# Whole-row scans, a four-to-a-partition slot layout, half chunks and Sqrt roots in an RWKV layer with mixture of experts

## The chip, the cores and the metric

One Trainium2 chip, and of it one core. The metric is the device time of one execution in microseconds (us), the median of the timed runs. Engines: PE (TensorE, matmul; PEld is its weight load), DVE (VectorE), ACT (ScalarE), POOL (GpSimd), SP (SyncE, which here only issues DMAs). Each takes its own instructions in order, and they wait for one another by semaphores.

## The reference

The input x is (2, 2048, 128) in fp32, two sequences of 2,048 tokens. First comes an RWKV block, then a norm, then a top-1 mixture of 8 experts with a capacity of 512 tokens each, then a norm:

```python
h = layer_norm(x); hp = shift(h)                      # ln1; hp is h one token back
k, v = mix(h, hp, mix_k) @ w_tk, mix(h, hp, mix_v) @ w_tv
r = sigmoid(mix(h, hp, mix_r) @ w_tr)
y = wkv(time_decay, time_first, k, v)                 # scan over the tokens: running log-max, sums
x1 = x + r * y
h2 = layer_norm(x1); hp2 = shift(h2)
kk = square(relu(mix(h2, hp2, cmix_k) @ w_ck))        # 128 -> 512
x2 = x1 + sigmoid(mix(h2, hp2, cmix_r) @ w_cr) * (kk @ w_cv)
z = layernorm(x + x2)
gates = softmax(z @ wg); idx = argmax(gates)          # 8 experts
loc = cumsum(one_hot(idx)) - 1                        # rank in the expert; >= 512 is dropped
out = gate * (gelu(z_e @ w1[e] + b1[e]) @ w2[e] + b2[e])   # for a dropped token: 0
result = layernorm(z + out)
```

## The kernel before, in words

Tokens are cut into tiles of 128 and chunks of four tiles (512 tokens); eight chunks, four per sequence. A chunk goes through these steps, in the names of the order table: `ln1`, `ln1m`, `n1` (statistics and norm 1), `kmm`, `vmm`, `rmm` (PE: k, v, r), `m1` to `m3` (DVE: the scan of the running maximum `Mx`, L715, and what follows), `s` (the scan of the sum `Sx`, L739), `d1`, `d2`, `bv`, `aa` (the scan of the numerator `Ax`, L770), `df`, `yq`, `yy`, `ry` (the output y), `x1`, `x1s`, `x1m`, `x2d` (residual and norm 2), `ck`, `kk1`, `kk2`, `cr`, `cv` (channel mix; `cv` is 16 matmuls, 32 instructions in the trace, into the one bank `ps_cv`), `p2`, `zz`, `zs`, `zm`, `x3` (norm 3; `zm` on POOL is the reciprocal root, L364 and L365), `lg`, `r0` to `r4`, `rc`, `ri`, `oh` (routing: logits, maximum, index, one-hot, rank by matmuls, slot `sidx`). `r4` on POOL is the scatter: one indirect DMA for each tile, 128 rows of 130 floats into the DRAM tensor `disp`, at slot e * 512 + rank.

The order in which each engine does these steps is written out by hand in the table `ORDER`, one string per engine. Nothing else decides it. A scan over a chunk needs the last value of the chunk before, so `carry` (L698) copies one column into the first column of the chunk's own buffer (L705), or sets it at the start of a sequence (L702). Dummy matmuls (`hot`, L1171, and eleven wide ones at L1178) stand in PE's order; they compute nothing that is used.

SP loads x, weights, fills `disp`, loads w2 (L311); after the last scans w1 (L317) into the tiles that these used, and b2; after the last scatter the dispatched rows of each expert into `er` (L323, x_raw in the trace); and it stores the rows of dropped tokens (L330), which ACT and DVE have scaled (L615, L1028).

Then the experts, 8 of them. PE turns the rows of an expert (`expand`), ACT rounds them to `xhi`, DVE takes the rest `xlo` (L980), and `first` multiplies with w1 in three matmuls of 512 columns for each of four blocks (L1216 to L1218: hi x hi, lo x hi, hi x lo). ACT does the Gelu (L635) and `second` multiplies with w2 (L1193). The results are worked off in units, `UNITS`: experts 0 to 6 whole, expert 7 in two halves. `gated` on DVE adds b2, multiplies with the gate and adds the row (L993, L997), then statistics; `e_rstd` on POOL makes the reciprocal root of a unit, except for the last three (`OWN_RSTD`), for which DVE does it by three Newton steps (`rsqrt`, L847 to L857); `finish` normalizes (L1019), and POOL's `send` scatters 128 rows with each indirect DMA into the output (L453), 32 in all.

## Time and profile before

| | |
|---|---|
| timed runs | 264.37 us median of 3 (260.57 to 265.3) |
| profiled execution | 259.62 us; span 257.9 us, clock 0.968 |
| busy, share of the span | PE 87%, DVE 79%, POOL 68%, ACT 61%, PEld 66% |
| last scatter issued / first expert's rows turned | 175.02 us / 181.04 us |
| last matmul ends / last send starts | 238.0 us / 249.96 us |

The span runs from the first to the last instruction. An engine's share is an average over stages with different limits, so the stages are to be read one by one. A row of the trace gives start and length in us, the engine, the line of the kernel and the operation, written tile <- read tiles; a number in brackets is the idle time of the engine before it and what ended it. One matmul in fp32 is two instructions in the trace.

### The profile page before, as it was taken

The page shows a single profiled execution, that of the slowest core. Times are in us where ns is not written, and L with a number is a line of the kernel's source. Part 1 is how long each engine was busy: PE and PEld are TensorE (multiplying, and loading weights), DVE is VectorE, ACT ScalarE, POOL GpSimd, SP SyncE. Part 2 cuts the span into 40 slices and gives each one's busy share as a digit, 9 for nine tenths or more (in the row PEclk, how much of TensorE's full clock was granted, in tenths as well). Part 3 has the DMA queues.
Part 4 walks back from the last instruction along what each step waited for, and adds up shares of the span by engine and source line. Part 5 has one row for each costly group of instructions (what it writes and reads, how often), then busy time and mean ns, then how long its engine had stood idle before and what let it go on. Part 6 is the DMA issues. An engine that isn't in the chain of part 4 may idle for free.

```text
span 257.9 us, 4453 instructions
## 1 busy us (share of the span) xinstructions
PE 223.4 (87%) x1350; PEld 169.0 (66%) x1350; DVE 203.6 (79%) x735; ACT 156.0 (61%) x265; POOL 175.2 (68%) x236
## 2 busy tenths in 40 slices
PE   5898996999998999999999898799899999997000
PEld 5556554586557676859597768674699999986000
DVE  2989999999999999999997766781257777769830
ACT  2179589978899799975947771248644444433000
POOL 4499973977999577878898877472005687776740
PEclk9999999999999999999999999999999999999755
DMA  6999700000000000101851010013990010010100
GB/s 202 299 202 206 204 0 0 4 1 0 0 0 3 0 1 10 34 0 30 255 180 34 28 47 32 8 38 97 306 269 13 31 40 35 31 40 24 42 31 10
DMA packets 26600, 17.94 MB, mean 70 GB/s; under 512 B 2311, under 2 KB 24347, under 8 KB 26576
## 3 DMA queue, kind: packets, MB, share of 16 engines
q1 hardware_dynamic: 24384, 13.97, 21.7%
q0 software_dynamic: 2048, 3.67, 4.2%
q8 instruction: 11, 0.18, 0.3%
q14 instruction: 13, 0.11, 0.1%
q10 hardware_dynamic: 144, 0.02, 0.1%
HBM read 9.76 MB, written 8.45 MB: 71 GB/s over the span
## 4 chain that ended last, share of the span: by engine, by line
PE 41%; DVE 19%; issue 6%; POOL 4%; ACT 4%; DVEq 0%; POOLq 0%; ACTq 0%
PE ps_cv L1193 6%; PE ps_cv L1133 6%; PE ps_cr L1193 4%; PE ps_h L1178 4%; PE ps_h L1109 3%; PE ps_h L1171 3%; DVE st L650 3%; PE ps_cr L1146 2%; PE ps_tb L1052 2%; POOL xn L383 1%; PE ps_h L1216 1%; PE ps_h L1218 1%; PE ps_h L1217 1%; PE ps_ta L1052 1%; DVE mv L656 1%
## 5 line engine op out<-in xcount | busy, mean ns | idle before, releaser
L432 POOL DMA_INDIRECT disp<-rows,sidx x32 | 35.2, 1099 | 13.0 <-issue 8.3
L365 POOL TENSOR_TENSOR rs<-lnw,mhalf 128x4 f32<-128x4 f32 x30 | 33.2, 1106 | 2.5
L1109 PE MATMUL ps_h<-cx,wck_sb 128*128 128x512 f32 x64 | 30.5, 599 | 1.6 <-DVE cx L828 1.6
L1133 PEld LDWEIGHTS ps_cv<-wcv_sb,kk 128*128 128x128 f32 x256 | 29.4, 192 | 1.8 <-ACT kk L579 0.9
L1133 PE MATMUL ps_cv<-wcv_sb,kk 128*128 128x128 f32 x256 | 30.0, 275 | 0.1
L635 ACT ACTIVATE kk<-ps_h,vcol 128x512 f32<-128x512 f32 x16 | 11.0, 688 | 26.0 <-PE ps_h L1218 25.9
L364 POOL TENSOR_SCALAR lnw<-mv 128x4 f32<-128x4 f32 x30 | 9.1, 304 | 25.2 <-DVE mv L656 23.7
L453 POOL DMA_INDIRECT out_dram<-xn,tid x18 | 18.0, 1000 | 8.9 <-DVE xn L1019 5.0
L576 ACT ACTIVATE kk<-ps_h 128x512 f32<-128x512 f32 x32 | 17.9, 591 | 9.6 <-PE ps_h L1109 9.6
L383 POOL TENSOR_SCALAR x2n<-x,rs,nmr 128x128 f32<-128x128 f32 x32 | 20.5, 652 | 0.9
L383 POOL TENSOR_SCALAR xn<-x_raw,rs,nmr 128x128 f32<-128x128 f32 x28 | 19.6, 712 | 0.8
L1109 PEld LDWEIGHTS ps_h<-cx,wck_sb 128*128 128x128 f32 x64 | 11.1, 190 | 10.9 <-issue 9.7
L453 POOL DMA_INDIRECT out_dram<-x2n,tid x14 | 14.0, 998 | 5.7 <-issue 3.1
L579 ACT ACTIVATE kk<-kk 128x1024 f32<-128x1024 f32 x16 | 16.9, 1057 | 0.5
L1193 PEld LDWEIGHTS ps_cv<-w_sb,kk 128*128 128x128 f32 x144 | 16.7, 192 | 0.8 <-ACT kk L635 0.5
L1193 PE MATMUL ps_cv<-w_sb,kk 128*128 128x128 f32 x144 | 17.0, 276 | 0.1
L1057 PE MATMUL ps_vr<-hT,wm_sb 128*128 128x512 f32 x32 | 16.6, 602 | 0.0
L1171 PEld LDWEIGHTS ps_h<-ident 128*128 128x128 f32 x136 | 15.9, 192 | 1.0 <-issue 1.0
L1171 PE MATMUL ps_h<-ident 128*128 128x128 f32 x136 | 16.5, 276 | 0.0
L1058 PE MATMUL ps_vr<-hT,wm_sb 128*128 128x512 f32 x32 | 16.3, 592 | 0.0
L375 POOL TENSOR_SCALAR nmr<-mv 128x4 f32<-128x4 f32 x15 | 6.0, 399 | 14.0 <-DVE mv L656 13.9
L650 DVE BATCH_NORM_STATS2 st<-z 128x6 f32<-128x128 f32 x64 | 14.0, 279 | 0.4
(180 smaller groups left out, 607.8 us busy)
## 6 DMA issues: line engine op xcount, KB each, us to landing
disp<-fill SPq DMA_DIRECT2D x8, 260.0 KB, 7.4
x_raw<-disp SPq DMA_DIRECT2D x8, 260.0 KB, 5.5
x_raw<-in_x_dram SPq DMA_DIRECT2D x8, 256.0 KB, 5.3
w_sb<-in_w_dram SPq DMA_DIRECT2D x8, 256.0 KB, 5.9
out_dram<-rows SPq DMA_DIRECT2D x8, 256.0 KB, 3.9
EF<-in_w_dram SPq DMA_DIRECT2D x4, 256.0 KB, 3.4
AB<-in_w_dram SPq DMA_DIRECT2D x4, 256.0 KB, 6.5
disp<-rows,sidx POOLq DMA_INDIRECT x32, 2.4
```

Of the source, the lines that this page charges most:

```text
L365: last = g.tensor_tensor(dst, w, mhalf[:, 0:w.shape[1]], ALU.pow)
L383: last = g.tensor_scalar(dst(j), src(j), rs[:, k, p, j:j + 1], nmr[:, k, p, 1, j:j + 1], ALU.mult, ALU.add)
L432: g.indirect_dma_start(out=disp[:, :], out_offset=bass.IndirectOffsetOnAxis(ap=sidx[p][:, j:j + 1], axis=0), in_=rows[:, t0[c] + j, :], in ...
L453: g.indirect_dma_start(out=out_rows, out_offset=bass.IndirectOffsetOnAxis(ap=tid[:, e, j0 + j:j0 + j + 1], axis=0), in_=eo[u % NEO][:, j, ...
L576: a.activation(kk[p][:, f, 0:ntok[c]], ps_h[f % 2][:, 0:ntok[c]], ACT.Relu).then_inc(s("relu"), 1)
L579: a.activation(both, both, ACT.Square).then_inc(s("kka"), 1)
L650: last = v.bn_stats(st[k][i % 2][:, j, :], src(j))
L1057: t_.matmul(dst[:, 0:ntok[c]], wm_sb[:, r, 0, :], hT[c % 2][:, 1:ntok[c] + 1], start=True, stop=False)
L1109: t_.matmul(ps_h[f % 2][:, 0:ntok[c]], wck_sb[:, f * P:(f + 1) * P], cx[c % 2][:, 0:ntok[c]], start=True, stop=True).then_inc(s("hmm"), 1)
L1133: last = t_.matmul(ps_cv[:, j * C:(j + 1) * C], kk[p][:, f, j * TILE:(j + 1) * TILE], wcv_sb[:, f, :], start=(f == 0), stop=(f == FB - 1))
L1171: t_.matmul(ps_h[0][:, 0:P], ident[:, :], ident[:, :], start=True, stop=True)
L1193: last = t_.matmul([ps_cv, ps_cr][u % 2][:, j * C:(j + 1) * C], kk[p][:, f, t], w2_sb[:, e, f, :], start=(f == 0), stop=(f == FB - 1))
```

## The change

1. **Scans over whole rows.** `Mx`, `Sx` and `Ax` hold a whole sequence (2,048 columns); a chunk's scan writes to its place and takes its initial value from the column before. `carry` and its copies are gone; three memsets stand at the start. `Mx` and `Sx` lie in the tile of w2, so SP loads w2 only after the last scan, behind w1.
2. **Slots lie four to a partition.** Slot s of an expert is partition s // 4, tile s % 4, and no longer partition s % 128.
3. **Chunks 6 and 7 end in halves.** From `cv` on, the steps run over a list `POST` of ten pieces: six whole chunks and four halves of two tiles. The small routing tiles are doubled; the last half has its logits in `ps_k`.
4. **Last units' roots.** Experts 6 and 7 are two units each, ten in all. `RSTD_ON` says who makes the root: POOL for units 0, 1, 3, 4, ACT's Sqrt with a reciprocal on DVE for units 2 and 5 to 9. For expert 7, gate * b2 is added to the rows ahead (`gated_b2`), so that `gated` reads PSUM directly; its units have banks and lanes of their own.
5. **`first`** does hi x hi, lo-w1 x hi, and then hi-w1 x lo of x; the wait for `xlo` stands before the third matmul only for the first block.
6. **New orders** of all four engines, eleven wide dummies become seven, and `hot` of 6 x 6 and 2 x 16 becomes `hot` 36 in eight groups and `keep` 36 in nine. POOL's `xx` could be put on DVE by a switch, but all stay on POOL.

```diff
+POST = [(c, 0, 4) for c in range(6)] + [(c, j, 2) for c in (6, 7) for j in (0, 2)]
+WHOLE = 6
+RSTD_ON = "PPAPPAAAAA"
+STEPS = "r2 g0 f0 r3 g1 f1 r4 g2 f2 r5 g3 f3 r6 g4 f4 r7 g5 f5 b7 g6 g7 f6 f7 g8 f8 g9 f9"
-HOT = [6, 6, 6, 6, 6, 6, 16, 16]
+HOT = [5, 5, 5, 5, 4, 4, 4, 4]
+KEEP = [4, 4, 4, 4, 4, 4, 4, 4, 4]
+WARM = 7
-    disp_t = disp[:, :].rearrange("(e j p) r -> e p j r", p=TILE, j=SPE)
+    disp_t = disp[:, :].rearrange("(e p j) r -> e p j r", p=TILE, j=SPE)
-        Mx = two("Mx", [P, CH + 1])
+        scans = w2_sb[:, :, :, :].rearrange("p e f c -> p (e f c)")
+        Mx, Sx = scans[:, 0:T], scans[:, T:2 * T]
+        Ax = sb("Ax", [P, T])
-        UNITS = [(e, 0, SPE) for e in range(E - 1)] + [(E - 1, 0, SPE // 2), (E - 1, SPE // 2, SPE // 2)]
+        UNITS = [(e, 0, SPE) for e in range(WHOLE)] + [(e, j, SPE // 2) for e in range(WHOLE, E) for j in (0, SPE // 2)]
...
+            def deviation(e):
+                for u in range(NU):
+                    if UNITS[u][0] == e and RSTD_ON[u] == "A":
+                        p, js = lane(u)
+                        act.wait_ge(s("e_mv"), u + 1)
+                        a.activation(lnw[:, 0, p, js], mv1[p][:, js, 1], ACT.Sqrt, bias=eps[:, 0:1]).then_inc(s("e_sd"), 1)
...
+                    if f == FB - 1:
+                        deviation(e - 1)
...
-                first = carry(c, Sx, 1.0, s("s0"))
-                v.tensor_tensor_scan(Sx[p][:, 1:n + 1], EF[p][:, 0, 0:n], EF[p][:, 1, 0:n], first,
+                v.tensor_tensor_scan(scanned(c, Sx), EF[p][:, 0, 0:n], EF[p][:, 1, 0:n], initial(c, Sx, 1.0),
...
+                if RSTD_ON[u] == "A":
+                    dve.wait_ge(s("e_sd"), RSTD_ON[:u + 1].count("A"))
+                    chain(v.reciprocal(rs[:, 0, p, js], lnw[:, 0, p, js]))
...
-                pe.wait_ge(s("e_xlo"), e + 1)
                     t_.matmul(ps_e[f][:, :], w1hi_sb[:, e, cols], xhi[p], start=True, stop=False)
-                    t_.matmul(ps_e[f][:, :], w1hi_sb[:, e, cols], xlo[p], start=False, stop=False)
-                    t_.matmul(ps_e[f][:, :], w1lo_sb[:, e, cols], xhi[p], start=False, stop=True).then_inc(s("e_h"), 1)
+                    t_.matmul(ps_e[f][:, :], w1lo_sb[:, e, cols], xhi[p], start=False, stop=False)
+                    if f == lo:
+                        pe.wait_ge(s("e_xlo"), e + 1)
+                    t_.matmul(ps_e[f][:, :], w1hi_sb[:, e, cols], xlo[p], start=False, stop=True).then_inc(s("e_h"), 1)
```

Of `ORDER` one line, POOL's end, before and after (`zm` a root, `r4` a scatter; numbers are chunks before and pieces after):

```diff
-    zm:6 r4:5 zm:7 r4:6 r4:7
+    zm:6 zm:7 r4:5 zm:8 zm:9 r4:6 r4:7 r4:8 r4:9
```

Now the instructions as they stand. First POOL at the end of routing before, from the normalization of chunk 7 for norm 2 on (L364 and L365 are a root, the DMAs are scatters of one tile each):

```order
L383 TENSOR_SCALAR x2n<-x,rs,nmr 128x128 x4
L432 DMA disp<-rows,sidx 4096x130 x8
L364 TENSOR_SCALAR lnw<-mv 128x4
L365 TENSOR_TENSOR rs<-lnw,mhalf 128x4
L432 DMA disp<-rows,sidx 4096x130 x4
L364 TENSOR_SCALAR lnw<-mv 128x4
L365 TENSOR_TENSOR rs<-lnw,mhalf 128x4
L432 DMA disp<-rows,sidx 4096x130 x8
```

And the same place after (L412 and L413 are the root):

```order
L431 TENSOR_SCALAR x2n<-x,rs,nmr 128x128 x4
L482 DMA disp<-rows,sidx 4096x130 x8
L412 TENSOR_SCALAR lnw<-mv 128x2
L413 TENSOR_TENSOR rs<-lnw,mhalf 128x2
L412 TENSOR_SCALAR lnw<-mv 128x2
L413 TENSOR_TENSOR rs<-lnw,mhalf 128x2
L482 DMA disp<-rows,sidx 4096x130 x4
L412 TENSOR_SCALAR lnw<-mv 128x2
L413 TENSOR_TENSOR rs<-lnw,mhalf 128x2
L412 TENSOR_SCALAR lnw<-mv 128x2
L413 TENSOR_TENSOR rs<-lnw,mhalf 128x2
L482 DMA disp<-rows,sidx 4096x130 x8
```

Two roots have become four, and both that belong to the last scatters stand ahead of all eight of these. PE in the same place before, from the last logits on (L1157 to L1161 the ranks, L1171 and L1178 dummies, L1052 the turning of an expert's rows):

```order
L1146 MATMUL ps_cr<-wg_sb,x3T 128x8 x4
L1157 MATMUL ps_cr<-oh,tri 128x32
L1158 MATMUL ps_cr<-ohs,ones 128x32
L1161 MATMUL ps_cr<-oh,ones 128x24
L1161 MATMUL ps_cr<-oh,ones 128x16
L1161 MATMUL ps_cr<-oh,ones 128x8
L1171 MATMUL ps_h<-ident 128x128 x16
L1178 MATMUL ps_h<-wck_sb,ident 128x512 x11
L1052 MATMUL ps_ta<-ident,x_raw 128x128 x4
```

And after, from the turning of the last half's rows on (L1298 and L1305 dummies):

```order
L1171 MATMUL ps_tb<-ident,rows 128x128 x2
L1268 MATMUL ps_cr<-wg_sb,x3T 128x8 x2
L1268 MATMUL ps_k<-wg_sb,x3T 128x8 x2
L1298 MATMUL ps_h<-ident 128x128 x4
L1280 MATMUL ps_cr<-oh,tri 128x16
L1281 MATMUL ps_cr<-ohs,ones 128x16
L1284 MATMUL ps_cr<-oh,ones 128x8
L1280 MATMUL ps_k<-oh,tri 128x16
L1281 MATMUL ps_k<-ohs,ones 128x16
L1284 MATMUL ps_k<-oh,ones 128x8
L1298 MATMUL ps_h<-ident 128x128 x24
L1305 MATMUL ps_h<-wck_sb,ident 128x512 x7
```

Behind the last rank there are now 24 short dummies and 7 wide ones, where there were 16 and 11, and four more stand ahead of the ranks. Last, ACT in the last two experts after (L708 Gelu, L698 Sqrt of a unit's variances, L715 a Sqrt on nothing); before, there were only the Gelus:

```order
L708 ACTIVATE kk<-ps_vr,vcol 128x512
L698 ACT_TABLE_LOAD
L698 ACTIVATE lnw<-mv,eps 128x4
L708 ACT_TABLE_LOAD
L708 ACTIVATE kk<-ps_h,vcol 128x512 x2
L708 ACTIVATE kk<-ps_k,vcol 128x512
L708 ACTIVATE kk<-ps_vr,vcol 128x512
L698 ACT_TABLE_LOAD
L698 ACTIVATE lnw<-mv,eps 128x2 x2
L715 ACTIVATE x3T<-zero 128x1
L698 ACTIVATE lnw<-mv,eps 128x2 x2
```

Table loads now stand between Gelus, and one follows the last Gelu.

## Rows read from the trace of the kernel before

**Rows 1.** Busy time by stretch: stretch, its length, busy us (x instructions) per engine, clock, DMA share, GB/s.
```profile
36.00:123.50 87.50, 84.17 (x476) 59.06 (x475) 87.30 (x254) 76.17 (x123) 69.07 (x92) 1.00 0.03 7
123.50:161.10 37.60, 35.35 (x255) 28.27 (x254) 29.55 (x136) 23.66 (x42) 31.07 (x40) 1.00 0.31 97
```

**Rows 2.** Timeline of DVE at one scan: start, duration, line, operation, out<-in.
```profile
37.20 0.14 DVE L705 COPY Mx<-Mx 128x1 f32<-128x1 f32 x1
37.26 1.27 DVE L715 TENSOR_TENSOR_SCAN Mx<-vcol,Mx,ps_k 128x512 f32<-128x512 f32 x1
```

**Rows 3.** Timeline of DVE at the first scan; in brackets idle time before and its releaser.
```profile
12.18 1.22 DVE L715 TENSOR_TENSOR_SCAN Mx<-vcol,ps_k 128x512 f32<-128x512 f32 x1 [0.34 <-PE ps_k L1058]
```

**Rows 4.** Timeline of POOL at the end of routing; first root of chunk 6, last eight scatters.
```profile
154.36 0.19 POOL L364 TENSOR_SCALAR lnw<-mv 128x4 f32<-128x4 f32 x1
154.64 1.04 POOL L365 TENSOR_TENSOR rs<-lnw,mhalf 128x4 f32<-128x4 f32 x1
...
165.99 1.07 POOL L432 DMA_INDIRECT disp<-rows,sidx  x1 [3.15 <-DVE sidx L968]
...
175.02 0.97 POOL L432 DMA_INDIRECT disp<-rows,sidx  x1 [0.30 <-issue]
```

**Rows 5.** Chain of waits up to the first expert: start, us, engine, tile, line.
```profile
167.92 3.68 PE ps_h L1171 x32
171.60 9.44 PE ps_h L1178 x22
181.04 0.45 PE ps_ta L1052 x4
...
181.52 0.61 ACT xhi L625
...
183.68 0.24 PE ps_h L1218
```

**Rows 6.** SP's issue of the dispatched rows, its landing, and that of w1 (second).
```profile
177.28 6.03 SPq L323 DMA_DIRECT2D x_raw<-disp  x8
...
DMA to landing us min/median/max: 2.9/5.5/6.1
...
DMA to landing us min/median/max: 2.9/6.0/6.8
```

**Rows 7.** ACT: a table switch, the scaling of dropped rows, the last Gelu, Gelu waits.
```profile
18.80 1.28 ACT L531 ACT_TABLE_LOAD   x1
20.09 0.60 ACT L531 ACTIVATE THR<-ps_vr 128x512 f32<-128x512 f32 x1
...
172.40 7.12 ACT L615 ACTIVATE rows<-rows,dsc 128x128 f32<-128x128 f32 x24 [3.21 <-DVE dsc L854]
...
233.44 0.69 ACT L635 ACTIVATE kk<-ps_vr,vcol 128x512 f32<-128x512 f32 x1
...
L635 ACT ACTIVATE kk<-ps_h,vcol 128x512 f32<-128x512 f32 x16 | 11.0, 688 | 26.0 <-PE ps_h L1218 25.9
```

**Rows 8.** Timeline of the last experts: PE's last matmuls, then DVE.
```profile
236.06 1.95 PE L1193 MATMUL ps_cv<-w_sb,kk 128*128 128x128 f32 x16
...
237.03 1.11 DVE L1019 TENSOR_SCALAR x2n<-z,mv,rs 128x128 f32<-128x128 f32 x4
...
239.97 0.17 DVE L1006 TENSOR_SCALAR lnw<-mv 128x2 f32<-128x2 f32 x1
...
242.37 0.60 DVE L1019 TENSOR_SCALAR x2n<-z,mv,rs 128x128 f32<-128x128 f32 x2
```

**Rows 9.** Timeline of POOL: the send after the last whole unit, and the last send.
```profile
238.94 1.03 POOL L453 DMA_INDIRECT out_dram<-x2n,tid  x1 [1.96 <-DVE x2n L1019]
...
249.96 0.97 POOL L453 DMA_INDIRECT out_dram<-xn,tid  x1 [0.30 <-issue]
```

**Rows 10.** All scatters of POOL (ns min/median/max), and the longest in the timeline.
```profile
L432 POOL DMA_INDIRECT disp<-rows,sidx x32: 966/973/2221, 99.8 to 175.0; - x32
...
101.75 2.22 POOL L432 DMA_INDIRECT disp<-rows,sidx  x1 [0.30 <-issue]
```

617 lines of the change are left out of this document (346 added, 271 removed), and 2 rows, old and new, of tables (place, stages).

## The prediction

> **What bounds the kernel now.** I read the page first, for the stages: the attention and routing part runs to about 176 us, the experts to 238, a tail without TensorE to the end. Then busy time by stretch [rows 1]. From 36 to 123.5 us DVE is busy 87.30 of 87.50 us: it is the bound, and only less DVE work shortens this stretch. From 123.5 to 161.1 DVE has gaps; PE (35.35 of 37.60) and POOL (31.07, the rest the 0.30 us between indirect DMAs) take over. The granted clock is 1.00 in both. Third, the timeline of POOL and the chain of waits at the end of routing [rows 4, 5]: after the last scatters, PE runs dummy matmuls (3.68 and 9.44 us) up to 181.04, and it is these, not the load of the dispatched rows, that the first expert waits for: that load is issued at 177.28 and the quickest one lands 2.9 us later, at 180.2 [rows 6]. Last, the experts' end: PE stops at 238.0 [rows 8], and then DVE walks two half units with a Newton iteration each, and POOL sends the last two tiles behind it, the last one at 249.96 [rows 9]. What follows that send (7 us) has no part in the change.
>
> The sum is made on the profiled execution: 259.62 us, span 257.9.
>
> **The change part by part.**
>
> *Scans over whole rows.* Eighteen 1-column copies of a carry leave DVE (three scans, six chunks that don't start a row), and six memsets become three. A copy lasts 0.14 us, but the scan behind it starts only 0.06 us after it [rows 2]: the gain lies between 18 x 0.06 = 1.1 us and 18 x 0.14 = 2.5. I take 1.1, since the starts show what the queue lost. The scans keep their length. At the start, chunk 0 is normalized ahead of chunk 1's statistics; the first scan waited 0.34 us for PE [rows 3], and that can vanish; I take 0.4. DVE being saturated behind it, both shift the rest: **1.5 us**. The other new orders move work within full queues; I cost them at nothing, with 2 us to either side. What covers them is that DVE's queue is never empty: if one moved step met a wait, all of DVE would be late by it, and PE, which has 2.25 us of slack in 37.6 [rows 1], soon after.
>
> *Loads of w2 move behind those of w1* (their tile now holds two scans). They are issued from about 127 us instead of 17. A load of 512 stretches takes SP 0.75 us to issue (6.03 / 8 [rows 6]); at twice that the eight are through at 139, land before 150, and nobody reads w2 before 181. Cost nothing; the cover is 30 us. What else is queued on SP behind them is the load of the dispatched rows, after 175.
>
> *Chunks 6 and 7 in halves.* POOL has now four reciprocal roots where it had two. One costs 0.28 + 1.04 us and 0.06 between [rows 4], and the same for two columns as for four, as it is fixed cost: 1.4 us each, so 2.8 more. Before, POOL waited 3.15 us for the slots of chunk 6 before its last eight scatters, up to 165.99 [rows 4], so its last root ended at 162.84. In its new queue the last root ends at 162.84 + 2.8 less some 0.6 us of waits that fall away, 165.0, and the eight scatters follow at once (the halves of chunk 6 are routed by then): last issue at 165.1 + 7 x 1.29 = 174.1 instead of 175.02, **0.9 us** sooner, and 2.4 with the shift. This gain is not cashed, for PE's queue is behind it. From the last root of routing (162.84) to the last rank matmul (167.92 [rows 5]) there were 5.1 us. A half needs less for each step (some 1.5 us over normalizing, transposes, copy, logits), but the other half's small operations and four dummy matmuls now stand between (0.92 us and about 0.6), so I keep 5.1: 170.1. Behind come 24 short dummies at 0.23 (3.68 us / 16) and 7 long ones at 0.86 (9.44 / 11), 11.5 us (each of these matmuls is two instructions in the trace): PE is free at 181.6, less the shift of 1.5: 180.1 instead of 181.04. **0.9 us**. The load is there by then: scatter end 175.1 + 1.3 + 2.9, less 1.5, is 177.8. So is ACT, whose 7.12 us of scaling dropped rows, done at 179.52 before [rows 7], starts some 3 us after the last slot and ends near 180.1.
>
> *Slots four to a partition.* The load becomes 128 stretches of 2,080 B for each expert instead of 512 of 520 B. The w1 loads of the kernel before have this form already (128 stretches of 2,048 B): they land 2.9 to 6.8 us after issue, the dispatched rows' 2.9 to 6.1 [rows 6]. I take 0; at best it shortens what PE's dummies cover anyway.
>
> *First expert: low half of x multiplied last.* Before, the copy (181.52, 0.61 us) was followed by DVE's subtraction, and only then came three matmuls, the last ending at 183.92 [rows 5]: 1.79 us, of which the subtraction and its waits are 0.85 and the matmuls 0.94. Now two of these run while DVE makes xlo, so the gain is between 0.4 and 0.7; I take **0.6 us**, two thirds of the matmuls. Later experts find xlo ready and gain nothing.
>
> *End of the experts.* Units 2 and 5 to 9 get their root from ACT's Sqrt and a reciprocal on DVE. That switches ACT's table: five loads more. In the middle ACT waits some 3.7 us per expert for PE before its second Gelu (25.9 us over seven experts [rows 7]), so two loads (2.6 us) are hidden there; without that cover they would stop PE for as long. At the end they are not. The last Gelu ends at 233.44 + 0.69 = 234.13; a table load takes 1.28 us and the next activation starts 1.29 us after it began [rows 7]; the root of 2 columns is between 0 and the 0.61 us of a 512-column copy, I take 0.2: 235.65. DVE's reciprocal (0.2, like any tiny operation there) and two normalizations (0.60) [rows 8] end at 236.5; a send starts 0.8 us behind one (237.03 + 1.11 = 238.14, and 238.94 [rows 8, 9]): 237.3. From there POOL has eight sends, 1.29 us apart like the scatters (165.99 to 175.02 for eight [rows 4]): the last starts at 246.3, against 249.96. The later units keep ahead of it: unit 8's products are there at 236.06, and products with statistics 1.5 (238.14 to 239.97, less a bias addition of 0.34 that is gone), root and reciprocal 0.4, normalizing 0.6 bring it, behind unit 7 (237.3), to 239.9, while POOL reaches it at 242.4. Gone are three Newton chains of 2.4 us (239.97 to 242.37 [rows 8]); but only 3.7 us are gained, since POOL's queue is late next. **3.7 us**.
>
> The Trainium skill ("ScalarE: Activation LUTs", What ACT_TABLE_LOAD costs) speaks against this part: a switch costs about 1.28 us of load and 1.38 us of draining, 2.66 in all. The rows have 1.28 us and no drain behind it [rows 7]; by that rule the sum's last term would be an estimated 2.3 us instead of 3.7.
>
> **Sum:** 0.9 (with the shift in it) + 0.6 + 3.7 = 5.2 us: 259.62 becomes 254.4.
>
> **Rivals.**
> *More upstream.* The copies cost their full 0.14 us (1.4 more), and the new orders of DVE and PE take out waits that I priced at nothing (2 us; for PE the normalized chunk 7 is now turned ahead of chunk 5's logits): shift 4.9, sum 8.6: 251.0. For it: PE's wait on rows and slots in 137 to 161. Against: DVE has no idle time before 123.5.
> *Tail only.* A moved step eats the shift, and PE's fill ends at 181 or later; xlo's and the end's gain stay, 4.3 us, or with a drain at each switch 2.9: 255.3 to 256.7. For it: 11.5 us of dummies behind the last rank against 13.1 before, while the last rank itself comes later. Against: nothing in the rows but the count.
> *Slower.* The 2 MB of w2 now travel while POOL, without slack, issues the scatters of chunks 2 to 4. A scatter took 0.97 us in the median but up to 2.22 [rows 10]. If the twelve took 2.22, POOL and what hangs on it would be 15 us late: 259.6 - 5.2 + 15 = 269.4. It decides for slower from nine such scatters (9 x 1.25 = 11 us). Against it: the one of 2.22 us began at 101.75 [rows 10], in a stretch in which DMA moved 7 GB/s [rows 1], so traffic is not what stretched it. No row here has a scatter in the midst of loads.
>
> **How the numbers follow.** Forecast, changes of 3 to 7.5 us: 0.48, of which 0.30 over the mark of 2% (5.2 us, about what a measurement of this kernel can tell from no change). More upstream: 0.22, faster. Tail only: 0.22, same. Slower: 0.08. So faster 0.52, same 0.40, slower 0.08. The three timed runs of before (260.57, 264.37, 265.3) lie 1 to 5.7 us above the profiled execution, so a median may lie higher by the same; I add 1.6 us, nearer to the low end, as the lowest agrees with the profile: 256.0. Low end: the upstream case, 251.0, less 1 us: 250. High end: tail only, 256.7, with nearly the full offset of the median, 4.8: 261.5. Outside lie the slower case and part of the others.
>
> **What would show it.** Right: POOL without a gap from the last roots to the last scatter; PE's long dummies ending near 180 with DVE's xlo subtraction finished inside the first expert's matmuls; an ACT table load right behind the last Gelu and a Sqrt at its end; first of the last eight sends some 0.8 us after the normalization that follows, then one each 1.29 us; the last send near 3.7 us sooner after the first expert's start than before. Wrong: DVE idle before 123 us for more than a few tenths; a PE gap at the first expert; scatters over 1.3 us between 125 and 150; a wait of PE for a Gelu between experts; or the last sends spaced wider than 1.29 us, which would mean that DVE or ACT, not POOL, sets the end.

## The result, and the profile after

The changed kernel takes 259.16 us in the median of 20 runs (255.86 to 262.93), the kernel before 264.10 (258.39 to 265.30): ratio 0.989, interval 0.984 to 0.994. That is faster, but by less than 2%. The ratio is taken over those executions of each kernel that lie within 1.5% of its fastest one, and here lies nearer to 1 than that of the two medians, 0.981. On the profile's scale 259.62 us became 255.93 (span 254.2): 3.7 us less, where the sum said 5.2 and named 254.4.

By stretch, of the changed kernel (stretch, length, busy us and instructions of PE, weight loads, DVE, ACT, POOL, then clock, DMA share, GB/s), against [rows 1]:

```profile
36.00:123.50 87.50, 84.86 (x472) 58.77 (x471) 87.08 (x241) 76.14 (x122) 73.54 (x92) 1.00 0.03 8
123.50:161.10 37.60, 35.12 (x240) 27.84 (x238) 28.38 (x133) 22.77 (x41) 30.21 (x41) 0.95 0.52 150
```

DVE is as full as before up to 123.5 us. New in the second line are the loads of w2 (150 GB/s) and a clock of 0.95. Where that comes from, by the microsecond:

```profile
142.00:143.00 1.00, 0.58 (x5) 0.35 (x5) 0.83 (x5) 0.38 (x2) 1.00 (x3) 1.00 0.06 16
143.00:144.00 1.00, 0.22 (x1) 0.23 (x2) 0.97 (x4) 0.95 (x4) 0.83 (x2) 0.68 0.00 0
144.00:145.00 1.00, 1.00 (x10) 0.94 (x9) 0.46 (x2) 0.07 (x1) 1.00 (x1) 0.50 0.00 0
...
146.00:147.00 1.00, 1.00 (x8) 1.00 (x7) 0.50 (x1) 0.46 (x1) 0.69 (x2) 0.62 0.03 8
```

PE was busy 0.80 of the first 2 us, and then runs at 0.50, which is 1.2 instead of 2.4 GHz, for some 3 us. The kernel before has 1.00 there.

POOL between 126 us and the last scatter, first of the kernel before (start, duration; in brackets idle time and what ended it), then of the changed one:

```profile
128.31 2.25 POOL L383 TENSOR_SCALAR x2n<-x,rs,nmr 128x128 f32<-128x128 f32 x4
...
133.35 1.07 POOL L432 DMA_INDIRECT disp<-rows,sidx  x1 [0.16 <-issue]
...
141.56 1.75 POOL L383 TENSOR_SCALAR x2n<-x,rs,nmr 128x128 f32<-128x128 f32 x4
143.48 1.07 POOL L432 DMA_INDIRECT disp<-rows,sidx  x1 [0.17 <-issue]
```

```profile
126.23 2.60 POOL L431 TENSOR_SCALAR x2n<-x,rs,nmr 128x128 f32<-128x128 f32 x4
...
132.41 1.46 POOL L482 DMA_INDIRECT disp<-rows,sidx  x1 [0.87 <-DVE sidx L1074]
...
135.47 1.35 POOL L482 DMA_INDIRECT disp<-rows,sidx  x1 [0.30 <-issue]
...
141.42 2.30 POOL L431 TENSOR_SCALAR x2n<-x,rs,nmr 128x128 f32<-128x128 f32 x4
143.90 1.41 POOL L482 DMA_INDIRECT disp<-rows,sidx  x1 [0.17 <-issue]
...
154.90 0.26 POOL L412 TENSOR_SCALAR lnw<-mv 128x2 f32<-128x2 f32 x1 [0.37 <-DVE mv L739]
...
165.20 1.06 POOL L482 DMA_INDIRECT disp<-rows,sidx  x1 [0.17 <-issue]
...
174.48 0.97 POOL L482 DMA_INDIRECT disp<-rows,sidx  x1 [0.31 <-issue]
```

DVE beside the first of these scatters:

```profile
132.25 0.68 DVE L941 TENSOR_TENSOR w1lo_sb<-EF,w1hi_sb 128x512 fp32r<-128x512 f32 x1
```

The lead over the kernel before is 2.08 us at chunk 6's normalization (128.31 - 126.23), more than the 1.5 of the sum; 0.94 at the next scatter, after a wait of 0.87 us for its slots; -0.42 at the scatter at 143.90, after scatters of 1.46 and 1.35 us and a normalization of 2.30 instead of 1.75; -0.54 at chunk 6's first root (154.90 against 154.36 in [rows 4]). Then POOL's 3.15 us wait for slots falls away [rows 4], two more roots are paid, and the last scatter is 0.54 us sooner, not 2.4.

The end of routing, of the changed kernel (PE's last rank, short and long dummies, the first transposes; SP's load; DVE's last slots; ACT), against [rows 5 to 7]:

```profile
169.79 0.18 PE L1280 MATMUL ps_k<-oh,tri 128*128 128x16 bf16 x1 [1.04 <-DVE oh L1046]
...
169.88 5.60 PE L1298 MATMUL ps_h<-ident 128*128 128x128 f32 x48
175.33 6.17 PE L1305 MATMUL ps_h<-wck_sb,ident 128*128 128x512 f32 x14
181.34 0.60 PE L1171 MATMUL ps_ta<-ident,x_raw 128*128 128x128 f32 x4
```

```profile
171.50 0.16 DVE L1074 SCALAR_TENSOR_TENSOR sidx<-slot,pen 128x2 uint32<-128x2 f32 x1 [0.77 <-DMA disp<-rows,sidx]
...
175.05 7.12 ACT L680 ACTIVATE rows<-rows,dsc 128x128 f32<-128x128 f32 x24 [5.00 <-DVE dsc L959]
182.07 0.57 ACT L690 ACTIVATE xhi<-ps_ta 128x512 fp32r<-128x512 f32 x1
...
183.96 0.69 ACT L708 ACTIVATE kk<-ps_h,vcol 128x512 f32<-128x512 f32 x1 [0.83 <-PE ps_h L1346]
```

PE is free at 181.34 (0.3 us later than 181.04 before), ACT at 182.07, where its copy of x's high half follows without a gap (181.52 before). The first Gelu starts at 183.96; in the kernel before it was 183.95. So all of the 3.7 us come after that. The end of the experts, against [rows 7 to 9]:

```profile
234.07 1.28 ACT L698 ACT_TABLE_LOAD   x1
235.37 0.48 ACT L698 ACTIVATE lnw<-mv,eps 128x2 f32<-128x2 f32 x2
```

```profile
235.90 0.60 DVE L1143 TENSOR_SCALAR x2n<-z,mv,rs 128x128 f32<-128x128 f32 x2
...
237.30 0.97 POOL L503 DMA_INDIRECT out_dram<-x2n,tid  x1 [1.26 <-DVE x2n L1143]
...
246.22 0.97 POOL L503 DMA_INDIRECT out_dram<-xn,tid  x1 [0.30 <-issue]
```

The first of the last eight sends starts at 237.30, the last at 246.22, 3.74 us before 249.96 [rows 9].

### The profile page after: what moved, and what is told of

It is laid out like the page before. It is cut to its first block and busy times, and to the rows that moved or that the text cites. A ratio compares the mean times of both kernels' runs of the same rounds, so it can differ in the third digit from the quotient of the medians.

```text
span 254.2 us, 4483 instructions
## 1 busy us (share of the span) xinstructions
PE 223.3 (88%) x1352; PEld 170.3 (67%) x1352; DVE 198.7 (78%) x720; ACT 166.0 (65%) x281; POOL 175.7 (69%) x236
## 3 DMA queue, kind: packets, MB, share of 16 engines
q0 software_dynamic: 2048, 3.67, 4.5%
## 5 line engine op out<-in xcount | busy, mean ns | idle before, releaser
L413 POOL TENSOR_TENSOR rs<-lnw,mhalf 128x4 f32<-128x4 f32 (+1 forms) x30 | 31.2, 1039 | 2.5
L1252 PE MATMUL ps_cv<-wcv_sb,kk 128*128 128x128 f32 x256 | 31.4, 281 | 0.0
L412 POOL TENSOR_SCALAR lnw<-mv 128x4 f32<-128x4 f32 (+1 forms) x30 | 7.6, 254 | 26.8 <-DVE mv L739 25.2
L503 POOL DMA_INDIRECT out_dram<-xn,tid x20 | 19.8, 988 | 8.5 <-issue 4.5
L431 POOL TENSOR_SCALAR x2n<-x,rs,nmr 128x128 f32<-128x128 f32 x32 | 24.2, 766 | 0.9
L708 ACT ACTIVATE kk<-ps_h,vcol 128x512 f32<-128x512 f32 x16 | 11.0, 688 | 20.2 <-PE ps_h L1346 19.8
L503 POOL DMA_INDIRECT out_dram<-x2n,tid x12 | 11.9, 994 | 5.1 <-DVE x2n L1143 2.5
L1320 PEld LDWEIGHTS ps_cv<-w_sb,kk 128*128 128x128 f32 x112 | 13.0, 192 | 0.8 <-ACT kk L708 0.5
L542 ACT ACTIVATE hT<-ps_ta,vcol 128x512 f32<-128x512 f32 x8 | 6.2, 774 | 11.2 <-PE ps_ta L1171 11.2
L1320 PE MATMUL ps_cv<-w_sb,kk 128*128 128x128 f32 x112 | 13.2, 276 | 0.1
L1320 PEld LDWEIGHTS ps_cr<-w_sb,kk 128*128 128x128 f32 x112 | 13.0, 192 | 0.3
```

The costliest lines, as they stand in the source:

```text
L413: last = g.tensor_tensor(dst, w, mhalf[:, 0:w.shape[1]], ALU.pow)
L431: last = g.tensor_scalar(dst(j), src(j), rs[:, k, p, j:j + 1], nmr[:, k, p, 1, j:j + 1], ALU.mult, ALU.add)
L503: g.indirect_dma_start(out=out_rows, out_offset=bass.IndirectOffsetOnAxis(ap=tid[:, e, j0 + j:j0 + j + 1], axis=0), in_=eo[u % NEO][:, j, ...
L1252: last = t_.matmul(ps_cv[:, j * C:(j + 1) * C], kk[c % 2][:, f, (j0 + j) * TILE:(j0 + j + 1) * TILE], wcv_sb[:, f, :], start=(f == 0), sto ...
L1320: last = t_.matmul(e_bank(u)[:, j * C:(j + 1) * C], kk[p][:, f, t], w2_sb[:, e, f, :], start=(f == 0), stop=(f == FB - 1))
```

## The experiments

All runs have the kernel before beside them on their chip. Its medians there are 262.9 to 263.6 us, where it was 264.1 beside the changed kernel; so when a run's median is held against the changed kernel's 259.16, up to 1.2 us of the difference can be the chip. "Profile" is the profiled execution's time. Positions in two profiles are compared only up to the point at which their clocks part.

### The old end of the experts in the changed kernel

```
-WHOLE = 6                  +WHOLE = 7
-RSTD_ON = "PPAPPAAAAA"     +RSTD_ON = "PPPPPPDDD"      (D: Newton chain on DVE)
-            a.activation(x3T[:, 0:1], zero[:, 0:1], ACT.Sqrt)
-            deviation(E - 1)
```

(The last expert's bias lands in another half of its tile in this kernel; no duration hangs on it.)

> The changed kernel with the end of the experts as it was before (one split expert, roots by POOL and by DVE's Newton chains, the bias of the last expert added after its products, old step order). Theory A, all of the 3.7 us that the profiled execution gained lie in this part and nothing upstream arrives: profile near 259.6 us, ratio to the kernel before 0.998 to 1.004; the first Gelu stays at 184.0 and the last send starts near 250.0. Theory B, the prediction's sum, in which the rest of the change is worth 1.5 us: profile near 258.1, first Gelu near 182.5. If the end were worth only 2.3 us (1.28 of load and 1.38 of draining at the switch), the profile would be 258.2 with the first Gelu at 184.0.

Profile 259.47 us, 3.54 above the changed kernel. Median 260.47 in 12 runs, beside 262.89 for the kernel before; ratio 0.994 (0.989 to 0.999), below the 0.998 to 1.004 of theory A. Up to the first expert nothing differs, and the last send is back where it was:

```profile
182.03 0.57 ACT L690 ACTIVATE xhi<-ps_ta 128x512 fp32r<-128x512 f32 x1
```

```profile
249.81 0.97 POOL L503 DMA_INDIRECT out_dram<-xn,tid  x1 [0.30 <-issue]
```

On the profile's scale theory A holds: the end of the experts is worth 3.6 us (249.81 - 246.22), and the rest nothing. The medians leave half for the rest: held each against its own kernel before, this run is 0.991 and the changed kernel 0.981, so the end is worth some 2.5 us of 4.9 there. Whether the other 2.4 are clock, chip or something upstream that one profile doesn't have is not shown.

### Hardly any traffic of w2

```
-sp.dma_start(w2_sb[:, e, :, :], w2[e].rearrange("(f p) c -> p f c", p=P))
+sp.dma_start(w2_sb[:, e, 0, 0:8], w2[e].rearrange("(f p) c -> p f c", p=P)[:, 0, 0:8])
```

> The changed kernel, but each of the eight loads of w2 brings 8 numbers a partition instead of 512; what the experts multiply is then not w2, and the output is another. Theory A, the traffic of w2 between 126 and 138 us stretches the scatters of chunk 2: the four take 1.07, 0.97, 0.97, 0.97 as before instead of 1.46, 0.99, 1.35, 0.97, the last scatter starts 0.8 us sooner (173.7), and the profile is some 0.8 us shorter (255.1). Theory B, the traffic costs nothing: scatters and the profile as in the changed kernel, 255.9.

With 82 instead of 260 GB/s in 130 to 140 us the scatters of chunk 2 still took 1.46 and 1.35 us. This traffic doesn't stretch them; the theory of the slower rival is out. The profile was not 255.1 or 255.9 but 259.21, which neither theory had (median 258.59 in 4 runs, beside 262.89 for the kernel before). PE's timeline is that of the changed kernel up to 164 us; then the clock fell twice:

```profile
164.00:168.00 4.00, 3.51 (x20) 3.33 (x19) 1.97 (x14) 0.76 (x2) 3.03 (x5) 0.59 0.03 11
...
171.00:175.00 4.00, 3.49 (x19) 3.50 (x20) 2.83 (x21) 0.76 (x2) 2.85 (x4) 0.57 0.10 30
```

The 48 short dummy matmuls took 7.21 us instead of 5.60. That opened the question of the clock.

### A second look at the kernel before

> The kernel before once more, for a profile of another execution. Its timed executions show a mean clock of 0.949 to 0.961 mostly and 263 to 264 us, the profiled one 0.968 and 259.6. Theory clock: this profile shows half-speed stretches somewhere between 120 and 176 us, each behind a stretch in which PE idled, and the time is longer by about what they cost. Theory other: clock 1.00 until 238 and the longer time lies in scatters or loads.

262.92 us, 3.3 more than the first profile of the same kernel. The first profile in 164 to 174 us, then the second:

```profile
164.00:168.00 4.00, 2.12 (x25) 1.79 (x23) 2.24 (x15) 1.65 (x4) 1.71 (x2) 1.00 0.03 11
168.00:174.00 6.00, 6.00 (x38) 4.58 (x38) 4.97 (x28) 2.78 (x8) 4.48 (x6) 1.00 0.10 30
```

```profile
164.00:168.00 4.00, 2.12 (x22) 1.79 (x21) 2.29 (x16) 1.31 (x3) 1.36 (x2) 0.92 0.01 2
168.00:174.00 6.00, 6.00 (x32) 6.00 (x33) 4.47 (x26) 2.77 (x8) 4.56 (x5) 0.50 0.12 35
```

PE was busy 2.12 of 4 us in both. In one execution the clock stays, in the other it is at half for the next 6 us, the short dummies take 6.71 instead of 3.68 us [rows 5], and everything after them is 3 us later. So an idle stretch of PE doesn't always bring the clock down. In the 23 timed executions of the kernel before that stood beside three of the runs below, time goes with the mean clock: 259.9 to 262.3 us at 0.961 to 0.968, 262.5 to 263.4 at 0.955 to 0.958, 263.8 to 265.7 at 0.949 to 0.951.

### Dummies in PE's gaps, at 140 to 144 us and at 161 to 170 us

```
+FILL = [3, 4]
-... kk1:6 cr:6 lg:4 x3:5 x1m:7              +... kk1:6 cr:6 fill:0 lg:4 x3:5 fill:1 x1m:7
second kernel also:
-KEEP = [4, 4, 4, ...]                       +KEEP = [2, 1, 4, 1, 4, 2, 4, 4, 4, ...]
-x3:7 oh:6 lg:7 keep:0 oh:7 x3:8 keep:1 x3:9 lg:8 lg:9 keep:2 oh:8 oh:9 ...
+x3:7 keep:0 oh:6 keep:1 lg:7 keep:2 oh:7 keep:3 x3:8 keep:4 x3:9 lg:8 keep:5 lg:9 keep:6 oh:8 keep:7 oh:9 ...
```

> The changed kernel with seven more dummy matmuls of 128 columns on PE, three in the gap of 0.73 us at 140.3 and four in the gap of 1.19 us at 142.6 us, behind which the clock fell to 0.50 from 143.7 to 146.6. Theory clock, PE's idle time there brings the clock down: no half-speed stretch at 143 to 147, the products of chunk 6 end 1.5 us sooner on PE, POOL loses its wait of 0.37 us at 154.9, profile 255.5; its mean clock rises by 0.006 or more. What falls behind 160 us is untouched, so the median (259.2 for the changed kernel) gains 1 us at most. Theory no clock, the fall comes with or without dummies: the same 0.83 in 140 to 150, profile 255.9 or later.

Seven dummies: median 256.77 us, ratio 0.973 (0.969 to 0.977), profile 255.31. The half-speed stretch is gone:

```profile
143.00:144.00 1.00, 0.76 (x8) 0.57 (x7) 0.97 (x4) 0.94 (x4) 0.82 (x2) 1.00 0.00 0
144.00:145.00 1.00, 1.00 (x15) 0.99 (x14) 0.92 (x7) 0.59 (x1) 1.00 (x1) 1.00 0.00 0
```

From chunk 6's first root on all is 0.6 to 0.7 us sooner (154.30 instead of 154.90, last rank 169.10 instead of 169.79), more than the 0.37 expected: a scatter that took 1.22 us at 146.88, beside a late DVE product with two SBUF inputs, is back at 0.97. Mean clocks of six executions are 0.965 to 0.978; the changed kernel's twenty have 0.936 to 0.970. The median is 2.4 us lower, not 1 at most: 15 of those twenty lie below 0.965 and none of these six, though the gaps behind 160 us are untouched. The other profiles bear out that the dummies matter at this place. Of the seven without them (the changed kernel and six of the runs here), six show the fall between 143 and 147 us; of the seven with them, none does (in the run with whole chunks it falls at 147, behind another gap). The exception is the run with the copies put back: the fall does not come every time. Why the clock also fell less behind 160 us in these six is not shown.

> The same seven, and ten more dummies in the gaps of PE between the small steps of routing chunk 7, from 161 to 170 us (0.64, 0.36, 0.29, 0.53 and 1.04 us idle); in two other executions of this timeline the clock fell there twice, from 164.9 to 168 and from 171.8 to 175, and the profile was 2.5 to 3.3 us longer. Theory clock: both falls are gone, the median comes down from 259.2 to the level of the undisturbed executions, 255.5 to 256.5, mean clock 0.970 or more in most executions; ratio to before 0.973. Theory no clock: median 259, clocks spread from 0.94 to 0.97 as before.

Both regions: median 257.45 us, PE busy 9.53 of 10 us in 160 to 170, clock 1.00, executions within 1.3 us of each other (256.48 to 257.75), ratio 0.975 (0.972 to 0.979). None of the four profiles with the second region filled has a fall up to 175 us; of the ten of the changed kernel and its variants without, five have one. But it is not faster than with seven, and its profile is 1.3 us longer. The reason is neither PE nor the clock:

```profile
172.35 0.16 DVE L1075 SCALAR_TENSOR_TENSOR sidx<-slot,pen 128x2 uint32<-128x2 f32 x1 [2.24 <-DMA disp<-rows,sidx]
```

```profile
175.62 7.12 ACT L681 ACTIVATE rows<-rows,dsc 128x128 f32<-128x128 f32 x24 [6.18 <-DVE dsc L960]
182.64 0.57 ACT L691 ACTIVATE xhi<-ps_ta 128x512 fp32r<-128x512 f32 x1
```

The last slots wait until the scatters that read the same slot buffer have landed (two buffers, and the halves use them up twice as often); the wait is 0.75 to 0.77 us in the eight profiles that show it with the gaps behind 160 us unfilled, and 2.24 and 2.20 in the two with both regions filled and two buffers. Why the scatters land later in these two is not shown. The scale for dropped rows, ACT's 24 scalings and x's high half queue behind it.

### The same for the kernel before

```
+if c == NCH - 1:      # behind the transposes: range(3); behind the logits: range(5)
+    for _ in range(3):
+        t_.matmul(ps_h[0][:, 0:P], ident[:, :], ident[:, :], start=True, stop=True)
```

> The kernel before, with eight more dummy matmuls of 128 columns on PE in the gaps of routing chunk 7 (three in the 0.69 us ahead of its logits, five in the 1.19 us ahead of its ranks), behind which the clock was at 0.50 from 167 to 174 us in the second profile of it. Theory clock: that stretch is gone in most executions, PE's fill ends at 181 and not at 184, median 260 to 261 instead of 263, ratio 0.988; then some 3 us of the spread between executions of the kernel before come from it. Theory none: median 263, ratio 1.000.

Median 261.53 us in 12 runs against 263.05; ratio 0.998 (0.994 to 1.003), which by itself shows no difference. Its profile has 1.00 in 164 to 174 us and the dummies 3.82 us, but so had the first profile without the eight, so that by itself shows nothing. The mean clocks do: 0.958 to 0.970 in all twelve, where 14 of the 23 executions beside them lie below 0.958. So the clock theory is borne out by the spread, but not its size: some 1.5 us of the median, half of what was expected. What else lowers the clock in the rest was not seen in a profile.

### The carry copies put back

```
+                if not row0[c]:
+                    v.tensor_copy(old[:, 0:1], Mx[:, col[c]:col[c] + 1])      (so for Sx and Ax)
```

> The changed kernel with 18 one-column copies put back ahead of the scans on DVE (they copy into a spare column, so the scans don't use them). Theory A, the queue loses 0.06 us for each and DVE sets when POOL can begin chunk 2's scatters: everything from 123 us on is 1.1 us later, the scatters of chunk 2 start at 133.5, the profile is 257.0. Theory B, 0.14 us each: 2.5 us later, 258.4. Theory C, what DVE saves before 123 us is absorbed by the waits behind it: the last scatter and the profile stay within 0.3 us of 174.5 and 255.9.

Profile 256.26, median 258.46 in 4 runs, ratio 0.988 (0.979 to 0.996). Against the changed kernel that is only 0.33 more, and looks like theory C. But this execution had no half-speed stretch at 143 us, so the run to compare with is the one with seven dummies, which had none either (255.31). There the difference is 0.95 us and the same all along: chunk 7's residual sum on POOL starts at 131.24 and 130.26, the last rank at 170.10 and 169.10, first with the copies, then with the seven dummies alone:

```profile
170.10 0.18 PE L1287 MATMUL ps_k<-oh,tri 128*128 128x16 bf16 x1 [1.03 <-DVE oh L1053]
```

```profile
169.10 0.18 PE L1281 MATMUL ps_k<-oh,tri 128*128 128x16 bf16 x1 [1.04 <-DVE oh L1047]
```

Theory A: 18 copies cost 1.0 us, and it arrives in full. So POOL's full queue passes on what the copies gave; what is missing at the end was taken by other steps.

### Slots of chunk 2 sooner

```
-r3:2 x1:7 x1s:7 r0:3 r4:2 r1:3          +r3:2 r4:2 x1:7 x1s:7 r0:3 r1:3
```

> The changed kernel with the slots of chunk 2 computed five DVE instructions sooner (ahead of the residual and statistics of chunk 7). Theory A, POOL sets the pace from here to the last scatter: it no longer waits 0.87 us at 131.5, all scatters come 0.8 us sooner, and so do the last slots, ACT's scaling of the dropped rows and the load for the experts: profile near 255.4, as PE's dummy matmuls (7 long ones) take part of it. Theory B, the moved step delays chunk 7's statistics by as much and POOL's root of chunk 7 becomes late instead: no change, 255.9 within 0.3.

Profile 258.39, median 258.50 in 4 runs, ratio 0.984 (0.976 to 0.993), with two falls of the clock behind 163 us, so its end tells nothing. Up to there:

```profile
131.59 1.49 POOL L482 DMA_INDIRECT disp<-rows,sidx  x1 [0.17 <-issue]
...
143.12 1.07 POOL L482 DMA_INDIRECT disp<-rows,sidx  x1 [0.86 <-DVE sidx L1074]
```

The wait of 0.87 us is gone and the scatters begin 0.82 us sooner, but then POOL waits 0.86 us for chunk 3's slots and 1.04 for chunk 4's; 0.55 us were left at the last root. The first scatter is no shorter for being moved, 1.49 us: beside it now runs another DVE product with two SBUF inputs (`cx`, 131.38 to 132.13). Theory A in part.

### DVE's two-input operations away from POOL

```
-ck:6 wl:0 x1m:7 ... r3:3 x3:5 wl:1 r0:4 ... rc:4 wl:2 ri:4 x2d:7 oh:4 wl:3 r2:4
+ck:6 x1m:7 ... r3:3 wl:0 wl:1 x3:5 wl:2 r0:4 ... rc:4 ri:4 x2d:7 oh:4 r2:4 ... zs:6 wl:3 r2:5
(with the seven dummies)
```

> The changed kernel with the seven dummies in PE's gaps at 140 to 144 us, and with four of DVE's subtractions for w1's low half (two inputs of 128x512 in SBUF, 0.68 us each) moved: none beside the scatters at 132.4 and 143.9 and the normalization at 141.4, two into DVE's idle time at 138, where POOL runs reciprocal roots, one into its idle time at 150. Theory port: a two-input operation of DVE on SBUF operands holds POOL up for most of its length; in the changed kernel such ones lie beside the scatters of 1.46, 1.35 and 1.41 us and beside the normalization of 2.30 us (0.97 and 1.75 us where none lies beside them). Then the normalization of chunk 7 takes 1.75 us, the scatter after it 1.0, that at 132.4 about 1.07, the one at 150 some 0.4 us more: last scatter 1.0 us sooner than in the run with the seven dummies alone, profile 254.3 against 255.3. Theory none: durations as before the move, 255.3.

```profile
132.59 1.07 POOL L483 DMA_INDIRECT disp<-rows,sidx  x1 [0.87 <-DVE sidx L1075]
...
138.90 0.54 POOL L424 TENSOR_SCALAR nmr<-mv 128x4 f32<-128x4 f32 x1
...
141.18 1.75 POOL L432 TENSOR_SCALAR x2n<-x,rs,nmr 128x128 f32<-128x128 f32 x4
143.42 1.07 POOL L483 DMA_INDIRECT disp<-rows,sidx  x1 [0.49 <-issue]
```

The durations are as the port theory said: 1.46 became 1.07, 2.30 became 1.75, 1.41 became 1.07, and a small operation of POOL beside which the subtractions now run went from 0.18 to 0.54. Of the gain 0.35 us arrived (profile 254.96 against 255.31; last scatters 0.3 us sooner), where 1.0 was expected. The three scatters and the normalization gave 1.65 us. Back went 0.36 in the small operation, 0.31 in a longer wait at 143 us, and 0.47 in three scatters (1.22, 1.15 and 1.01 us at 146.07, 147.59 and 149.05) that now meet other two-input operations of DVE; and this execution was 0.18 us late at 132 us. Median 256.43 us in 6 runs, against 256.77 with the seven dummies alone; ratio 0.976 (0.971 to 0.981).

### Fewer dummies at the end, and less scaling on ACT

```
-WARM = 7        +WARM = 3
second kernel also: -DROP_ON_DVE = 2     +DROP_ON_DVE = 4
```

> The changed kernel with three long dummy matmuls behind the last rank instead of seven (3.4 us less). Theory A, the prediction's reading, PE's fill decides the first expert: PE is free at 177.9, the transposes wait for the load (issued 176.8, landing from 179.7), and the first Gelu comes 1.0 to 1.5 us sooner, at 182.5 to 183; profile 254.6. Theory B, ACT's scaling of dropped rows, ended at 182.07, decides as much: the transposes come sooner, but the copy of x's high half stays at 182.07, the first Gelu at 183.96, profile 255.9 within 0.2. If the clock falls from idling PE, the profile gets longer than 255.9.

> As the run before, and DVE scales the dropped rows of four chunks instead of two, ACT those of four instead of six. Both theories of the run before then free ACT: 16 of its activations are 4.75 us, from 175.05 to 179.8; DVE's 16 take 3.6 us and end near 178.7. The load decides: transposes near 180.2, first Gelu near 182.4 instead of 183.96, profile 254.4. If it stays at 183.9, it is the load of the dispatched rows that lands late, and neither fill nor scaling.

Both profiles had the clock at half for some 13 and 7 us between 164 and 179 us (258.26 and 255.79 us), so their positions don't decide. In the median of 4 runs each the first is 0.6 us above the changed kernel (259.78; ratio 0.986, 0.981 to 0.990), the second 3.9 below (255.31; 0.964, 0.959 to 0.969). So three dummies were run again with both gap regions filled:

> The changed kernel with dummies in both gap regions and three long dummies at the end of the fill instead of seven, so that the earlier run with three is repeated with an undisturbed clock. Theory A (PE's fill alone decides the first expert): first high-half copy near 180.5, profile 1 us below that with seven (255.5 or less). Theory B (ACT's scaling of dropped rows ends at 181.4 to 182.6 and decides): PE's transposes are done by 180, but the copy starts where ACT ends its 24 scalings, the profile stays at 255.3 to 256.6.

```profile
179.99 1.08 PE L1172 MATMUL ps_ta<-ident,x_raw 128*128 128x128 f32 x4 [2.36 <-DMA x_raw<-disp]
```

```profile
182.80 0.57 ACT L691 ACTIVATE xhi<-ps_ta 128x512 fp32r<-128x512 f32 x1
```

Theory B: PE stops 3.4 us sooner and then waits for the load; x's high half starts at 182.80, when ACT has done its scalings (182.64 with seven dummies). And behind PE's idle 2.36 us the clock is at half: the transposes took 1.08 instead of 0.60 us, the clock is 0.50 in 180 to 186, the profile 257.89 instead of 256.59. Median 258.84 us in 4 runs, ratio 0.986 (0.980 to 0.992).

### All of the end's limits at once, and the version with everything

```
-sidx = two("sidx", [P, TPC], U32)        +sidx = [sb(f"sidx{i}", [P, TPC], U32) for i in range(4)]
-if q >= 2: dve.wait_ge(scat[q - 2], ...) +if q >= 4: dve.wait_ge(scat[q - 4], ...)
with both gap regions filled, WARM = 3, DROP_ON_DVE = 4
```

> The same, and four slot buffers instead of two, so that the last slots don't wait for scatters issued three to five scatters before to land (0.77 us in the changed kernel, 2.24 us in the run with dummies in both gaps), and half of the dropped rows scaled by DVE. Last slots at 169.9, scale ready at 173.5, ACT's 16 scalings done at 178.3, PE's fill done at 177.5; what is left is the load of the dispatched rows, issued at 176.1, whose first part lands at 179 to 180. First Gelu near 181.9 instead of 183.25 to 184.5, profile 253.9 or less, and no spread between executions from the slots' wait.

```profile
173.56 4.78 ACT L681 ACTIVATE rows<-rows,dsc 128x128 f32<-128x128 f32 x16 [4.09 <-DVE dsc L960]
...
181.70 1.39 ACT L709 ACTIVATE kk<-ps_h,vcol 128x512 f32<-128x512 f32 x2 [0.70 <-PE ps_h L1353]
```

The first Gelu starts at 181.70, 2.3 us sooner than in the changed kernel. ACT is done with its scalings at 178.3, and its copy of x's high half then waits 1.44 us for PE's transposes, that is for the load. PE idles 1.63 us ahead of these, and here the clock stays at 1.00. Median 253.66 us, ratio 0.967 (0.963 to 0.972), five of six executions within 0.3 us.

> Everything that helped, together: dummies in both gap regions, four slot buffers, three long dummies at the end, DVE scales four chunks' dropped rows, w1's subtractions moved away from POOL, slots of chunk 2 computed ahead of chunk 7's residual. If the lead that DVE has at 126 us (2.1 us over the kernel before) now travels through POOL (no wait of 0.87 us at 131.5, no scatter over 1.1 us up to 145), the last scatter starts near 172.5 instead of 173.9 in the run without the last two, and the profile is 252.5 with a median of 252.7. If the next wait takes it (slots of chunks 3 and 4, PE's products of chunk 6), it stays at 253.6.

Median 253.08 us in 6 runs (252.85 to 254.33), ratio 0.968 (0.961 to 0.974): the lowest median here, 6 us below the changed kernel's and 10 below that of the kernel before on its chip. Against the run before it, on another chip, the last two moves gave 0.6 us, not 1.2, and the two ratios, 0.967 and 0.968, don't tell them apart. Its profile is one of its two longest executions (254.33): DVE and POOL run 1.3 us late from the start, and from chunk 6's normalization (127.61) on it is 0.6 us shorter. The wait of 0.87 us is gone there too, but the scatter behind it takes 1.49 us beside `cx`, where none over 1.1 was expected.

### Chunks 6 and 7 whole

```
-POST = [(c, 0, 4) for c in range(6)] + [(c, j, 2) for c in (6, 7) for j in (0, 2)]
+POST = [(c, 0, 4) for c in range(8)]          (each step where its second half stood; seven dummies)
```

> The changed kernel with the seven dummies in the gaps at 140 to 144 us, but chunks 6 and 7 ended and routed whole, as before (each whole step stands where the second half's stood). The prediction gave the halves 0.9 us at the last scatter and at PE: the last scatter would then start 0.9 us later than 173.8 (the run with the seven dummies alone), POOL would wait some 3 us for the slots of chunk 6 after its last root, and the profile would be 256.2 instead of 255.3. If two roots fewer on POOL (2.2 us) are worth more than what the halves overlap, it is not slower: 255.3 or less.

Median 260.88 us in 12 runs, ratio 0.992 (0.987 to 0.996), 4.1 us above the same kernel with halves. In its profile (259.48 us):

```profile
158.81 0.19 POOL L382 TENSOR_SCALAR lnw<-mv 128x4 f32<-128x4 f32 x1 [4.66 <-DVE mv L709]
```

POOL waits 4.66 us for chunk 6's statistics ahead of its root and 2.42 for its slots, since PE now makes the products of chunk 6 behind the hidden layer of chunk 7. PE is busy 1.25 of the 2 us from 146, and the clock falls there and twice more; mean clocks are 0.940 to 0.970. So in this order whole chunks cost 4.1 us; part of it is clock, part the late place of chunk 6. That the halves are worth more than the 0.9 us of the sum is not shown by it, as the order was not made anew for whole chunks.

## Why the prediction missed its size

**The carries: right.** 18 copies at 0.06 us, 1.1 us; measured 1.0, up to the end.

**The start: not gained.** The first scan starts at 11.94 instead of 12.18, 0.24 of the 0.4 us taken. But chunk 1's statistics now stand behind the normalization of chunk 0, POOL gets them 0.3 us later, and ACT's chain behind them is late: DVE waits 1.66 us at 16.69 for the exponential, where it waited 0.61 before, and the scan of the sum starts 0.31 us later (16.69 instead of 16.38).

**"The other new orders ... I cost them at nothing": the step that failed.** They gave more than nothing upstream (the lead at 126 us is 2.1 us, of which the copies are 1.0) and took more than all of it between 126 and 154 us. The size is in the rows of POOL above: 0.35 us in chunk 6's normalization, 0.71 for chunk 2's slots, which DVE now computes behind chunk 7's residual and statistics, 0.80 in that chunk's four scatters, 0.55 in chunk 7's normalization, 0.37 of waiting for statistics that PE's half-speed products hold up; the eight scatters from 143.9 us on took 0.25 less. So 2.6 us go between 126 and 155 us, and against the lead of the copies alone the new orders come to 1.5 us of loss. That is within the 2 us to either side which the prediction named, but its sum had 0 there. The prediction read that POOL takes over from 123.5 us on, and then shifted its whole queue by what DVE had gained, without a look at what the new order puts beside POOL's operations. The runs show DVE's subtractions to be the cause of the longer scatters at 132.41 and 143.90 and of chunk 7's normalization, and the slots' place to be that of the wait. For chunk 6's normalization (2.60 us, in the run with the subtractions moved as well) and the scatter at 135.47 the cause is read from the trace: DVE's products for y run beside the one and its residual sum beside the other. The clock's fall costs 0.6 to 0.7 us; that each of these alone would have reached the end in full is not shown, since taking them away one by one gave 0.3 to 0.6 us each.

**Halves: the chain's length was right, its start was not.** From the last root's end to the last rank I kept 5.1 us; it is 4.8 (165.03 to 169.79). The fill behind it I had at 11.5, and it is 11.46. But the last root ended at 165.03, not 163.5. "Two columns cost the same as four" was off as well, to the good: 0.70 to 0.72 instead of 1.04 us, so four roots are some 1.3 us cheaper than counted. That the fill alone decides the first expert was wrong: ACT's scaling, put at 180.1, ended at 182.07. Of these 2 us the last slots' wait for a landed scatter is 0.77; the rest is that the last rank came at 169.79, where the sum had 168.6 with its shift. With 3.4 us less of fill it didn't start sooner.

**w2 moved, four slots to a partition: right.** Neither shows a cost: the scatters beside w2's loads are as long without its traffic. The eight loads of the dispatched rows are issued in 3.65 us instead of 6.03 and land after 2.6, 4.6 and 5.6 us (shortest, median, longest) instead of 2.9, 5.5 and 6.1 [rows 6], which nobody waits for while ACT is busy.

**xlo last: right.** From the start of x's high half to the first Gelu 1.89 us instead of 2.43; 0.54 gained, 0.6 predicted. It went to make up ACT's 0.55 us of delay.

**End of the experts: right.** First send at 237.3, last at 246.3 predicted; 237.30 and 246.22 measured. By the rule of the Trainium skill ("ScalarE: Activation LUTs", What ACT_TABLE_LOAD costs) the last term was to be 2.3 us. Behind the load at 234.07, 1.28 us long, the square root starts at 235.37: there is no drain of 1.38 us in the trace, and the term measured 3.7 (249.96 - 246.22).

**The rivals.** "Tail only" came true in the main: 255.3 to 256.7 against 255.93, PE's fill ending behind 181, and moved steps that eat the shift; it had 0.22. In part that is luck: its upper end stands on drains that are not there, and the 0.6 us for x's low half that it kept went to ACT's delay. "Slower" is out with the run without w2's traffic. What the prediction could have seen: [rows 4] show POOL waiting only 3.15 us in the last 20 us, so what DVE gains before must pass through a queue with nearly no slack, beside which the change moves operations.

**The median.** I put it 1.6 us above the profile, and it is 3.2 above (259.16 and 255.93). The two profiles were each among the executions with the highest clock of their kernels. At like mean clocks the change is worth about the same: 3.7 us (259.6 and 255.9 us at 0.968 and 0.970) and 4.0 (262.9 and 258.9 at 0.958 and 0.959). That the measured median lies within the stated range is owed to the range's width, not to the sum.

## What to carry to other kernels

A lead of the saturated engine passes through the next full engine only as far as nothing in the new order costs that engine time. Here the 1.0 us of the copies arrived, and the new order took 2.6 us from POOL between 126 and 155 us, by steps beside its operations, later inputs and a lower clock. So walk the next engine's queue to the end and look at what stands beside each of its operations in the new order. Where two or three engines become free within a microsecond of each other (here PE's fill, ACT's scaling, the load), a gain on one is worth nothing until all are moved, and then it is worth 2 us at once (first Gelu at 181.70 instead of 183.96). Gaps of PE in a stretch of short steps can be worth filling with dummies of just the gap's length (seven of them gave 2.4 us of the median, up to 0.5 of it perhaps the chip's; ten more gave nothing on top), and the spread of many executions with their clocks says more on this than one profile does.
